# Fused attention and feed-forward kernel: two matrix products split into float32r halves, their weights streamed from DRAM

## Chip, cores and metric

One NeuronCore of a Trainium2 chip. The metric is the device time of one execution of the whole program in microseconds (us), over 32 sequences of 256 tokens with 256 features. Lower is better.

## The reference, cut to what matters

```python
# conditioning: 16-head attention of one sequence to another, 16 features a head (16 softmax rows of 256 keys and one own key)
# then two layers (DEPTH = 2, HEADS = 8, DIM_HEAD = 64, INNER = 512, HID = 682, WINDOW = 128):
h = shift_token(x)                       # second half of the features, one token later
q, k, v = jnp.split(h @ wqkv, 3, axis=-1)
q, k = rotary_xpos(l2norm(q) * qs, l2norm(k) * ksc)
x = x + local_attention(q, k, v) @ wo
h = shift_token(x)
h = (h - mu) / jnp.sqrt(var + 1e-05) * lg + lb
a, g = jnp.split(h @ w1 + b1, 2, axis=-1)
x = x + (a * jax.nn.gelu(g, approximate=False)) @ w2 + b2
# out = x (residual) + the result, all in float32
```

## The kernel before, in words

The sequences go through four streams of steps, each named by a letter in the tables `ORDER`, `HEAD` and `TAIL`: A is the conditioning attention (`CONDITION`), R the q/k products with norm and rotation (`rotate_steps`), S the local attention (`attention_steps`), N the layer norm and the feed-forward part (`feed_forward_steps`). R, S and N run once for each of the two layers. For every engine one string of letters says whose next step comes next. The body string is gone through for passes 3 to 31, 29 times; `HEAD` covers the first three passes and `TAIL` the last ones. In a body pass the steps belong to up to four sequences: A to the newest one, and N of layer 1 to the one three passes older. Each engine takes its steps strictly in this order and waits on semaphores.

Steps that matter here, with their lines before:

- `("qk", (l, t, c))`: two 128x128 by 128x512 products on PE (L1032), then a copy out of PSUM on ACT (L735). Four such steps a layer, in float32. In the trace one float32 product is two records.
- `("mean")`, `("variance")`: sums over features by a matmul with a constant matrix (L1123, L1126); after the variance ACT takes Ln and Exp (L769, L771) and DVE scales the centred rows (L1424). Then `("hidden", (l, f))`: four float32 products of 128x128 by 128x256 for f below 5, two for the last (L1137, L1141), then Gelu on ACT (L781) and the gate on DVE (L1435).
- `("project", n)` of A already uses float32r halves: `products` (L802) forms low x high, high x low and high x high for each of two blocks of the contraction, three records where float32 has two.
- Between `("turn_q")` (L908) and `("score", 0)` (L920) A places its q and k parts in other partitions: SP issues twelve copies of 128 KB and a mask (L526, L536), SBUF to SBUF, and `("score", 0)` waits until they have landed. Copies of 6 KB (`load_maxima`, L547) follow during the scores, and `("prob", 0)` waits for the first.

All weights of both layers lie in SBUF, loaded once by SP after the first sequence's placements (`load_layers`). `b1_products` (L841) and `norm_weights` (L1240) fold the layer norm's scale and shift into the first feed-forward weights and biases.

```python
def products(to, held, moved):
    for k in range(KD):
        for a, b in ((1, 0), (0, 1), (0, 0)):
            last = mm(to, held(k, a), moved(k, b), start=(k == 0 and a == 1),
                      stop=(k == KD - 1 and a + b == 0))
```

## Time and profile before

| | us |
|---|---|
| median of 3 runs | 3502.51 (3501.65 to 3502.88) |
| the profiled execution, its own time | 3504.12 |
| its span, first to last instruction | 3502.3 |
| PE busy | 3421.9 (98%) |
| DVE busy | 2570.0 (73%) |
| ACT busy | 2251.5 (64%) |
| POOL busy | 825.3 (24%) |

Share of the span on the chain that ended last: PE 93%, DVE 3%. The granted TensorE clock is 0.987 of 2.4 GHz on average. DMA moved 99.58 MB, 28 GB/s over the span. A record of PE lasts longer than the step from it to the next one, since matmuls are pipelined: prices of products are taken from start to start.

### The profile page before, as it was taken

To read this page: it belongs to the slowest core of one execution; us is meant where nothing else is said; L and a number is where in the kernel's file an instruction comes from. 1 tells how busy PE (TensorE), PEld (TensorE's weight loads), DVE (VectorE), ACT (ScalarE), POOL (GpSimd) and SP (SyncE) were. 2 spreads that over 40 slices of the span, in tenths; PEclk is the share of its full clock that TensorE was granted. 3 is DMA by queue.
4 is the path that set the end of the run, shared out by engine and by line. 5 is a ranking of instruction groups with operands and counts; after the bars stand their busy time and mean duration, and the time that the engine had idled before them with its cause. 6 is when DMAs were issued, how large, how long until landed. Compare 5 with 4: busy or idle time off the path is not lost.

```text
span 3502.3 us, 58597 instructions
## 1 busy us (share of the span) xinstructions
PE 3421.9 (98%) x20976; PEld 2449.7 (70%) x20976; DVE 2570.0 (73%) x6403; ACT 2251.5 (64%) x5019; POOL 825.3 (24%) x882
## 2 busy tenths in 40 slices
PE   7899999999999999999999999999999999999997
PEld 4567777777777777777777777777777777777665
DVE  4677777777777777777777777777777777777754
ACT  1466766766766766766766766766766766766754
POOL 2122222222222222222222222222222222222201
PEclk7899999999999999999999999999999999999998
DMA  5221111111111111111110111110111110111000
GB/s 151 43 28 18 26 31 32 31 22 16 25 31 31 31 24 15 26 31 31 31 25 14 25 32 31 31 25 14 25 32 31 31 26 13 26 31 25 7 7 10
DMA packets 99200, 99.58 MB, mean 28 GB/s; under 512 B 9569, under 2 KB 97505, under 8 KB 98913
## 3 DMA queue, kind: packets, MB, share of 16 engines
q1 hardware_dynamic: 97552, 93.36, 15.7%
q8 instruction: 171, 2.80, 0.3%
q10 hardware_dynamic: 1360, 2.47, 0.2%
q14 instruction: 117, 0.95, 0.1%
HBM read 36.02 MB, written 8.39 MB: 13 GB/s over the span
## 4 chain that ended last, share of the span: by engine, by line
PE 93%; DVE 3%; issue 1%; ACT 1%; DMA 0%; POOL 0%; SPq 0%; POOLq 0%; DVEq 0%; ACTq 0%
PE ps L1137 16%; PE ps L1032 11%; PE ps L1148 8%; PE ps L802 7%; PE ps L1113 6%; PE ps L1046 6%; PE ps L1081 5%; PE ps L1103 5%; PE ps L1092 5%; PE ps L947 4%; PE ps L920 3%; PE ps L1066 3%; PE ps L937 3%; PE ps L972 2%; PE ps L1141 2%
## 5 line engine op out<-in xcount | busy, mean ns | idle before, releaser
L634 POOL TENSOR_TENSOR inv<-ssq_f,minus_half 128x16 f32<-128x16 f32 x128 | 419.2, 3275 | 933.7 <-DVE ssq_f L1361 933.6
L1137 PE MATMUL ps<-feed_area,w_s 128*128 128x256 f32 x2560 | 610.7, 384 | 3.6 <-DVE feed_area L1424 3.5
L755 ACT ACTIVATE attn_area<-attn_area,f_nb,inv 128x128 f32<-128x128 f32 (+1 forms) x1024 | 546.0, 535 | 61.8 <-DVE f_nb L1389 61.4
L1137 PEld LDWEIGHTS ps<-feed_area,w_s 128*128 128x128 f32 x2560 | 467.3, 191 | 77.4 <-DVE feed_area L1435 15.0
L708 ACT ACTIVATE cond_area<-ps 128x512 f32<-128x512 f32 x512 | 293.7, 592 | 257.8 <-PE ps L937 256.5
L1298 DVE TENSOR_REDUCE c_mx<-ps 128x2 f32<-128x512 f32 x512 | 345.5, 686 | 123.1 <-PE ps L920 121.9
L1385 DVE CUSTOM_DVE_ANT_0 attn_area<-ps,cst 128x128 f32<-128x128 f32 (+1 forms) x1024 | 303.7, 353 | 73.1 <-issue 69.2
L1148 PE MATMUL ps<-feed_area,w_s 128*128 128x256 f32 x1280 | 297.6, 380 | 0.7 <-DVE feed_area L1435 0.6
L746 ACT ACTIVATE attn_area<-ps 128x512 f32<-128x512 f32 x256 | 153.4, 599 | 224.7 <-PE ps L1066 222.8
L1435 DVE SCALAR_TENSOR_TENSOR feed_area<-ps,b_s,feed_area 128x256 f32<-128x256 f32 (+1 forms) x448 | 209.0, 477 | 80.8 <-ACT feed_area L781 72.5
L1148 PEld LDWEIGHTS ps<-feed_area,w_s 128*128 128x128 f32 x1280 | 233.2, 190 | 30.8 <-DVE feed_area L1435 2.1
L1400 DVE TENSOR_TENSOR attn_area<-attn_area,f_inv 128x768 f32<-128x768 f32 x256 | 245.8, 960 | 8.7
L781 ACT ACTIVATE feed_area<-ps,b_s 128x256 f32<-128x256 f32 x320 | 148.2, 472 | 157.8 <-PE ps L1137 156.3
L1032 PE MATMUL ps<-wqkv_s,X_cond 128*128 128x512 f32 x512 | 244.3, 599 | 0.7 <-ACT attn_area L735 0.7
L1032 PE MATMUL ps<-wqkv_s,X_ffn 128*128 128x512 f32 x512 | 241.2, 593 | 2.3 <-DVE X_ffn L1444 1.8
L1113 PE MATMUL ps<-attn_area,wo_s 128*128 128x256 f32 x1024 | 239.7, 382 | 0.9 <-ACT attn_area L762 0.7
L1092 PE MATMUL ps<-cst,attn_area 128*128 128x128 f32 x1536 | 221.3, 277 | 14.4 <-DVE attn_area L1400 7.8
L479 DVE COPY attn_area<-ps 128x384 f32<-128x384 f32 x256 | 141.7, 554 | 100.7 <-PE ps L1092 97.2
L1113 PEld LDWEIGHTS ps<-attn_area,wo_s 128*128 128x128 f32 x1024 | 189.3, 190 | 37.0 <-issue 11.9
L1092 PEld LDWEIGHTS ps<-cst,attn_area 128*128 128x128 f32 x1536 | 175.4, 142 | 55.9 <-issue 51.0
L624 POOL TENSOR_TENSOR cond_area<-cond_area 128x512 bf16<-128x512 f32 x64 | 113.4, 1772 | 412.6 <-DVE cond_area L1285 226.8
L1081 PE MATMUL ps<-attn_area 64*128 64x128 f32 (+1 forms) x2048 | 204.7, 340 | 3.3 <-ACT attn_area L762 1.9
(157 smaller groups left out, 6817.5 us busy)
## 6 DMA issues: line engine op xcount, KB each, us to landing
cond_area<-cond_area SPq DMA_DIRECT2D x384, 128.0 KB, 4.7
res_rows<-in_x SPq DMA_DIRECT2D x32, 256.0 KB, 2.7
out<-res_rows SPq DMA_DIRECT2D x32, 256.0 KB, 2.1
x_rows<-in_x SPq DMA_DIRECT2D x31, 256.0 KB, 2.7
f_rows<-in_side SPq DMA_DIRECT2D x31, 256.0 KB, 3.0
wqkv_s<-in_wqkv SPq DMA_DIRECT2D x2, 1536.0 KB, 8.7
cond_area<-cond_area SPq DMA_DIRECT2D x128, 6.0 KB
w_s<-in_w SPq DMA_DIRECT2D x2, 768.0 KB, 11.4
```

The lines of the kernel that those rows point to most:

```text
L634: nc.gpsimd.tensor_tensor(inv[:, l, t, :], ssq_f[:, l, t, :], minus_half[:, :], ALU.pow).then_inc(SL[l]["inv_norm"], 1)
L708: nc.scalar.activation(cpT[:, u % CPB, :], ps[:, c_bank("prob", u), :], ACT.Exp, scale=float(C_SCALE)).then_inc(S["c_probs"], 1)
L755: nc.scalar.activation(soft[:, h % SOFT, lo:hi], soft[:, h % SOFT, lo:hi], ACT.Exp, bias=f_nb[:, l, q, h:h + 1], scale=inv[:, l, q, h:h + ...
L1032: last = mm(ps[:, R0, :], shifted(X_in[l])[:, k, t * P:(t + 1) * P], wqkv_s[:, l, k, c * INNER:(c + 1) * INNER], start=(k == 0), stop=(k = ...
L1081: last = mm(score_part(h, q), qT[r:r + FDH, p, q * P:(q + 1) * P], kT[r:r + FDH, p, 0:keys], start=True, stop=True)
L1092: last = nc.tensor.transpose(ps[:, t_bank(name, h), c * P:(c + 1) * P], soft[:, h % SOFT, c * P:(c + 1) * P], ident)
L1113: last = mm(ps[:, t_bank(name, 0), m * N:(m + 1) * N], wo_s[:, l, h, m * P:(m + 1) * P], oT[:, h, :], start=(h == 0), stop=(h == HP - 1))
L1137: last = mm(ps[:, N0 + f % 2, c * N:(c + 1) * N], w1_s[:, l, k, lo:lo + P], hn[:, k, :], start=(k == 0), stop=(k == KD - 1))
L1148: mm(ps[:, N0 + m, 0:N], w2_s[:, l, f, m * P:(m + 1) * P], hid[:, f, :], start=(f == 0), stop=False)
L1298: V.tensor_reduce(c_mx[:, :, u], ps[:, c_bank("score", u), :].rearrange("p (q k) -> p q k", q=TILES), AX_X, ALU.max).then_inc(S["c_max"], 1)
L1385: V.tensor_tensor_reduce(out=soft[:, h % SOFT, lo:hi], in0=score_part(h, q), in1=mask[:, lo:hi], scale=1.0, scalar=3 * NEG, op0=ALU.add, o ...
L1400: V.tensor_tensor(both, both, f_inv[:, l, 2 * p:2 * p + 2, 1:4].rearrange("p h (c a) -> p h c a", a=1) .broadcast_to([P, 2, 3, P]), ALU.mu ...
```

## The change

The q/k products and the first feed-forward products go through `products` with float32r halves of both operands. Per layer and sequence the moving or held activations are split by two DVE operations: `x_parts` before the first q/k step, `hn_high` and `hn_low` after the layer norm. The weights' halves (2.1 MB a layer for q/k, 2.84 MB for feed-forward) are twice the size of the weights, so SBUF holds one layer's: both layers' halves are made once, stored in DRAM (`qk_stored`, `w1_stored`), and after each use ACT issues the load of the other layer's: one transfer for q/k, three for feed-forward. The areas for it come from a reused `mix` buffer and from buffers moved in SBUF. All order tables are new.

```diff
+        qk_w, w1_w, qk_early = (nc.alloc_sbuf_tensor_at(name, [P, cols], F32R, offset=at)
+                                for name, cols, at in (("qk_w", 2 * KD * QK, QK_AT), ("w1_w", 2 * KD * W1C, W1_AT),
+                                                       ("qk_early", 2 * KD * QK, W1_AT)))
+        qk_stored = nc.dram_tensor("qk_stored", [DEPTH, P, 2 * KD * QK], F32)
+        w1_stored = nc.dram_tensor("w1_stored", [DEPTH, P, 2 * KD * W1C], F32)
...
+            def keep_qk(l):
+                sp.wait_ge(halves_made, QK_HALVED[l])
+                sp.dma_start(qk_stored[l], (qk_w, qk_early)[l][:, :].bitcast(F32)).then_inc(kept, 16)
+
+            def keep_w1(l):
+                sp.wait_ge(halves_made, W1_HALVED[l])
+                sp.dma_start(w1_stored[l], w1_w[:, :].bitcast(F32)).then_inc(kept, 16)
...
             for i in range(seqs + LAGS):
+                if i == 2:
+                    keep_w1(0)
...
                     place_parts(i)
+                    if i == 1:
+                        keep_w1(1)
+                        tiled(w1_raw, w1[0], w1_loaded)
                     load_maxima(i)
...
# ACT, step qk, after the last copy and the squares
+                        to = streamed_after(l, seq)
+                        if t == TILES - 1 and to is not None:
+                            act.wait_ge(kept, 32)
+                            act.dma_start(qk_w[:, :].bitcast(F32), qk_stored[to]).then_inc(qk_streamed, 16)
# ACT, step hidden, after the Gelu of f = 1, 3 and 5
+                    if f % 2 == 1 and to is not None:
+                        act.wait_ge(kept, 64)
+                        lo, hi = W1_CUTS[f // 2:f // 2 + 2]
+                        act.dma_start(w1_chunk(w1_w, f // 2).bitcast(F32), w1_stored[to][:, 2 * KD * lo:2 * KD * hi]
+                                      ).then_inc(w1_streamed[f // 2], 16)
# PE, step qk
-                    for k in range(KD):
-                        last = mm(ps[:, R0, :], shifted(X_in[l])[:, k, t * P:(t + 1) * P],
-                                  wqkv_s[:, l, k, c * INNER:(c + 1) * INNER],
-                                  start=(k == 0), stop=(k == KD - 1))
+                    last = products(ps[:, R0, :], lambda k, a: x_parts[:, a, k, t * P:(t + 1) * P],
+                                    lambda k, a: qk_halves(qk_w)[:, a, k, c * INNER:(c + 1) * INNER])
# PE, step hidden
-                        pe.wait_ge(SL[l]["normed"], upto(seq, "normed", 1))
+                        pe.wait_ge(SL[l]["normed"], upto(seq, "normed", 3))
...
+                    if f % 2 == 0:
+                        streamed(seq, l, w1_streamed[f // 2])
+                    w, at = w1_halves(w1_w, f // 2), 2 * P * (f % 2)
+                    for c in range(2 if f < HFULL else 1):
+                        lo, hi = at + c * P, at + c * P + (P if f < HFULL else LASTW)
+                        last = products(ps[0:hi - lo, N0 + f % 2, c * N:(c + 1) * N], lambda k, a: w[:, a, k, lo:hi],
+                                        lambda k, a: (hn_high, hn_low)[a][:, k, :])
# DVE, setup: split_qk(0), split_qk(1) in rotation_tables; norm_weights moved to the second sequence
+                        V.tensor_scalar(high, w1_raw[:, k, lo:hi], ln_gs[:, l, k:k + 1], None,
+                                        ALU.mult).then_inc(halves_made, 1)
+                        V.scalar_tensor_tensor(low, w1_raw[:, k, lo:hi], ln_gs[:, l, k:k + 1], high.bitcast(F32),
+                                               op0=ALU.mult, op1=ALU.subtract).then_inc(halves_made, 1)
# DVE, step qk (l, 0, 0)
+                    V.tensor_copy(x_parts[:, 0], shifted(X_in[l])).then_inc(SL[l]["x_halved"], 1)
+                    V.tensor_tensor(x_parts[:, 1], shifted(X_in[l]), x_parts[:, 0].bitcast(F32),
+                                    ALU.subtract).then_inc(SL[l]["x_halved"], 1)
# DVE, step variance, after the scaling
+                    V.tensor_copy(hn_high[:, :, :], hc[:, :, :]).then_inc(SL[l]["normed"], 1)
+                    V.tensor_tensor(hn_low[:, :, :], hc[:, :, :], hn_high[:, :, :].bitcast(F32),
+                                    ALU.subtract).then_inc(SL[l]["normed"], 1)
# setup steps on PE and DVE
-                     (0, "score", 0): b1_products(0), (0, "mean", (0, 0)): b1_products(1),
+                     (1, "score", 0): b1_products(1), (1, "mix", 0): b1_products(0),
-                                   (0, "mix", 0): norm_weights(0), (0, "mean", (0, 0)): norm_weights(1)})
+                                   (1, "score", 0): norm_weights(1), (1, "mix", 0): norm_weights(0)})
```

**First place: PE in a body pass, from the variance product of layer 1 (the row with `mean_w`) to its first hidden product.** `cond_area` rows are score and prob steps of A, `attn_area` rows the local attention's scores; in the change `qk_w` is a q/k step and `hn_high` the first hidden product. Before:

```order
L1126 MATMUL ps<-feed_area,mean_w 128x256
L920 MATMUL ps<-cond_area 128x256 x2
L1081 MATMUL ps<-attn_area 128x256 x2
L1081 MATMUL ps<-attn_area 128x128 x4
L1081 MATMUL ps<-attn_area 128x256 x2
L937 MATMUL ps<-cond_area 128x256 x2
L1137 MATMUL ps<-feed_area,w_s 128x256 x4
```

Of the change:

```order
L1196 MATMUL ps<-feed_area,mean_w 128x256
L1011 MATMUL ps<-cond_area 128x256 x2
L994 MATMUL ps<-cond_area 128x256 x2
L881 MATMUL ps<-qk_w,x_parts 128x512 x6
L1011 MATMUL ps<-cond_area 128x256 x2
L881 MATMUL ps<-hn_high,w_w 128x256
```

The local attention's scores have moved ahead of the variance; a q/k step and one more prob step stand between instead.

**Second place: ACT in a body pass, around the first feed-forward transfer** (`w_w<-w_stored`). `cond_area` is the copy of the turned queries from which the query placements are made; `feed_area` rows with `b_s` are Gelus of layer 0. Of the change:

```order
L740 ACT_TABLE_LOAD
L846 ACTIVATE feed_area<-ps,b_s 128x256
L824 ACTIVATE attn_area<-ps 128x384
L756 ACTIVATE cond_area<-ps 128x512
L824 ACTIVATE attn_area<-ps 128x384
L795 ACTIVATE attn_area<-ps 128x512
L799 ACTIVATE attn_area<-attn_area 128x1024
L846 ACTIVATE feed_area<-ps,b_s 128x256
L857 DMA w_w<-w_stored 128x2048
```

ACT had no transfer in a body pass; now the first of a layer's four is issued five operations behind the query copy.

**Third place: SP in the second pass** (`cond_area` x5, x7 and x4 are placements and maxima of the second sequence). Of the change:

```order
L575 DMA cond_area<-cond_area 16x8x512 x5
L585 DMA cond_area<-key_mask 1x16x256
L575 DMA cond_area<-cond_area 16x8x512 x7
L569 DMA w_stored<-w_w 128x5544
L528 DMA feed_area<-in_w 128x2x1386
L596 DMA cond_area<-cond_area 3x4x256 x4
```

A store of 2.84 MB and a load of 1.4 MB now stand on SP's queue between the placements and the maxima.

## Rows read from the trace of the kernel before

**Rows 1.** The page's part 1: busy us, share of the span, instructions of each engine.

```profile
PE 3421.9 (98%) x20976; PEld 2449.7 (70%) x20976; DVE 2570.0 (73%) x6403; ACT 2251.5 (64%) x5019; POOL 825.3 (24%) x882
```

**Rows 2.** Busy time by stretch: first sequence, ten body passes, the end's start.

```profile
core 0: us, PE busy (x) PEld busy (x) DVE busy (x) ACT busy (x) POOL busy (x), PEclk, DMA share, GB/s
0.00:86.00 86.00, 59.78 (x285) 35.13 (x286) 34.93 (x72) 16.63 (x32) 18.03 (x37) 0.76 0.52 147
...
1611.30:2660.80 1049.50, 1047.21 (x6521) 755.30 (x6520) 796.35 (x1990) 704.60 (x1570) 256.19 (x270) 1.00 0.16 26
...
3290.00:3400.00 110.00, 103.58 (x556) 73.94 (x555) 70.93 (x209) 70.08 (x161) 16.34 (x9) 0.98 0.02 6
```

**Rows 3.** Timeline of PE, float32: start us, us, line, tiles, shapes, records.

```profile
1515.33 1.88 PE L1032 MATMUL ps<-wqkv_s,X_cond 128*128 128x512 f32 x4
1517.05 0.82 PE L1092 MATMUL ps<-cst,attn_area 128*128 128x128 f32 x6
1517.70 1.89 PE L1137 MATMUL ps<-feed_area,w_s 128*128 128x256 f32 x8
1519.43 0.60 PE L908 MATMUL ps<-cst,cond_area 128*128 128x128 f32 x4
```

**Rows 4.** Timeline of PE, products of float32r halves (types print as f32).

```profile
1509.76 0.28 PE L802 MATMUL ps<-in_high,cw_low 128*128 128x256 f32 x1
...
1510.71 0.28 PE L802 MATMUL ps<-in_high,cw_high 128*128 128x256 f32 x1
...
1512.78 0.40 PE L802 MATMUL ps<-cw_low,in_high 128*128 128x512 f32 x1
...
1515.09 0.40 PE L802 MATMUL ps<-cw_high,in_high 128*128 128x512 f32 x1
```

**Rows 5.** Groups of DVE and PE by line: busy us, mean ns | idle before.

```profile
L1279 DVE CAST cond_area<-cond_area 128x512 bf16<-128x512 f32 x32 | 13.7, 427 | 1.1
L1424 DVE TENSOR_TENSOR feed_area<-feed_area 128x512 f32<-128x512 f32 x64 | 44.0, 688 | 7.9 <-ACT feed_area L771 6.4
L841 PE MATMUL ps<-cols,w_s 128*128 128x1 f32 x80 | 10.2, 263 | 0.0
```

**Rows 6.** Timeline, all engines: layer 1's variance product to its first hidden product.

```profile
2083.66 0.60 PE L1126 MATMUL ps<-feed_area,mean_w 128*128 128x256 f32 x2
...
2084.09 0.38 PE L920 MATMUL ps<-cond_area 97*128 97x256 bf16 x2
...
2085.25 0.69 DVE L1424 TENSOR_TENSOR feed_area<-feed_area 128x512 f32<-128x512 f32 x1
...
2085.92 0.39 PE L937 MATMUL ps<-cond_area 100*128 100x256 bf16 x2
...
2086.15 1.03 PE L1137 MATMUL ps<-feed_area,w_s 128*128 128x256 f32 x4
```

**Rows 7.** Timelines of PE and SP: turned queries, placements issued, first score.

```profile
2044.04 0.60 PE L908 MATMUL ps<-cst,cond_area 128*128 128x128 f32 x4
...
2045.30 4.44 SPq L526 DMA_DIRECT2D cond_area<-cond_area  x7
...
2056.50 0.40 PE L920 MATMUL ps<-cond_area 97*128 97x256 bf16 x2
```

**Rows 8.** The placements' line: time from issue to landing.

```profile
DMA to landing us min/median/max: 3.3/4.7/6.6
```

**Rows 9.** Stretches (columns as in rows 2): placements running; weights loading.

```profile
2047.00:2055.00 8.00, 8.00 (x58) 5.61 (x56) 7.45 (x23) 2.38 (x5) 6.30 (x3) 1.00 1.00 105
...
80.00:85.00 5.00, 4.22 (x12) 2.85 (x12) 0.69 (x1) 0.00 (x0) 0.00 (x0) 0.66 1.00 413
```

More of the change, by code:

```diff
@@ L75 @@
 W1C = 2 * HFULL * P + LASTW
+QK = 2 * INNER
+QK_AT = FEED_AT - 4 * 2 * KD * QK
+W1_AT = QK_AT - 4 * 2 * KD * W1C
+W1_CUTS = (0, 4 * P, 8 * P, W1C)
+STAGE = 4160
+QK_HALVED = (8, 10)
+W1_HALVED = (10 + 4 * KD * 3, 10 + 2 * KD * 3)
 ACT_TURNS = (1, 3, 5, 7)
@@ L248 @@
 PER_LAYER = dict(
+    x_halved=2,
     qk=TILES * 2, qk_copied=TILES * 2, squared=TILES, v_out=TILES, v_copied=TILES,
@@ L327, in take @@
                 return self.ap[:, self.at - cols:self.at]
-        front = Area("cond_area", 11776, COND_AT)
+        front = Area("cond_area", 10752, COND_AT)
         attn = Area("attn_area", 11264)
-        feed = Area("feed_area", 4096)
+        feed = Area("feed_area", 4096, FEED_AT)
         in_T, in_low = (nc.alloc_sbuf_tensor_at(name, [P, 2, KD, N], F32R, offset=COND_AT + 4 * front.at
@@ L344, in adaln_ffn_kernel @@
         co_T = front.take(2 * 2 * N).rearrange("p (g c) -> p g c", g=2)
-        mix = front.take(2 * 2 * D).rearrange("p (m c) -> p m c", m=2)
-        attn_c = front.take(TILES * D).rearrange("p (t c) -> p t c", t=TILES)
+        mix = front.take(TILES * D)
+        attn_c = mix.rearrange("p (t c) -> p t c", t=TILES)
         attn_T = co_T[:, 0, :].rearrange("p (k t) -> p k t", k=KD)
@@ L365, in adaln_ffn_kernel @@
         hc = feed.take(KD * N).rearrange("p (k t) -> p k t", k=KD)
+        hn_low, hn_high = (nc.alloc_sbuf_tensor_at(name, [P, KD, N], F32R, offset=FEED_AT + 4 * at)
+                           for name, at in (("hn_low", feed.at), ("hn_high", feed.at + KD * N + 2 * N)))
         hsq = feed.take(KD * N).rearrange("p (k t) -> p k t", k=KD)
@@ L368, in adaln_ffn_kernel @@
         xsum = rstd_s = feed.take(N)
-        hn = feed.take(KD * N).rearrange("p (k t) -> p k t", k=KD)
+        feed.take(KD * N)
         gate = feed.take(2 * N).rearrange("p (b t) -> p b t", b=2)
@@ L402, in adaln_ffn_kernel @@
         turns = area[:, 3072:3072 + C_COLS - C_COS]
+        qk_raw = [area[:, STAGE + l * KD * QK:STAGE + (l + 1) * KD * QK].rearrange("p (k c) -> p k c", k=KD)
+                  for l in range(DEPTH)]
+        w1_raw = feed.ap[:, 0:KD * W1C].rearrange("p (k c) -> p k c", k=KD)
         ps = ctx.enter_context(nc.psum_tensor("ps", [P, 8, 512], F32))
@@ L650, in step, with feed_free @@
                 (cond if name in CONDITIONING else layer)(seq, name, n)
-            run(pool, "Pool", step)
+            def feed_free():
+                pool.wait_ge(halves_made, W1_HALVED[0])
+            run(pool, "Pool", step, {(0, "mean", (0, 0)): feed_free})
         @block.scalar
@@ L662, in _ @@
             load(cwo_s[:, :, :], cwo, wv_loaded)
-            load(w1_s[:, 0], w1[0], w1_loaded[0])
+            for l in range(DEPTH):
+                load(qk_raw[l], wqkv[l][:, 0:QK], qk_loaded)
             def key_biased():
@@ L1208, in values_there, with split_qk @@
                 dve.wait_ge(setup_pool, 14)
+            def split_qk(l):
+                high, low = (qk_halves((qk_w, qk_early)[l])[:, a] for a in range(2))
+                dve.wait_ge(qk_loaded, 32)
+                V.tensor_copy(high, qk_raw[l]).then_inc(halves_made, 1)
+                dve.wait_ge(halves_made, QK_HALVED[l] - 1)
+                V.tensor_tensor(low, qk_raw[l], high.bitcast(F32), ALU.subtract).then_inc(halves_made, 1)
             def rotation_tables():
+                split_qk(0)
+                split_qk(1)
                 dve.wait_ge(turns_loaded, 32)
@@ L1329, in cond @@
                         V.reciprocal(c_r[:, :, :], c_den[:, :, :]).then_inc(S["c_mix"], 1)
-                        V.tensor_tensor(rows(mix[:, 1, :]), o[:, :, :, 0:CDH], rows(mix[:, 0, :]),
+                        V.tensor_tensor(rows(mix), o[:, :, :, 0:CDH], rows(mix),
                                         ALU.add).then_inc(S["c_mix"], 1)
```

209 lines of the change are left out of this document (117 added, 92 removed).

## The prediction, made before the change was timed

> **What bounds the kernel now.** First the busy line of the page: PE is busy 98% of the span, DVE 73%, ACT 64% [rows 1]. A share is an average, so next the busy time by stretch [rows 2]. Ten body passes, from one sequence's first transposes to those ten sequences on, last 1049.50 us and PE is busy 1047.21 of them, at a granted clock of 1.00, which is the 2.4 GHz level. A pass is 104.95 us, and PE waits 0.2 us visibly in it. DVE has 79.6 us of work in a pass and ACT 70.5. So 29 of the 32 passes are as long as PE's instructions are, and whatever shortens these shortens the pass, until another wait ends last. The beginning is different: in the first 86 us PE is busy 59.78 at a clock of 0.76, and there chains of DMA and DVE decide. Near the end (3290 to 3400) PE is still busy 103.58 of 110.
>
> **What the products cost.** PE's records overlap, so I take distances between starts. A float32 q/k step is four records from 1515.33 to 1517.05, 1.72 us; a full hidden step is eight from 1517.70 to 1519.43, 1.73 us [rows 3]. The kernel already has products of float32r halves in the same shapes [rows 4]. Eight distances of 256 columns take 1510.71 - 1509.76 = 0.95 us, 0.119 each; ten of 512 columns take 2.31 us, 0.231 each. So a q/k step becomes 6 x 0.231 = 1.39 us and saves 0.334; there are 32 x 2 x 4 = 256 of them: 85.5 us. A hidden step becomes 12 x 0.1188 = 1.425 and saves 0.305; 320 of them: 97.5 us; the 64 last ones, half as large, give 9.8. Together **192.8 us**, 6.0 in each sequence. The change needs six records for four, but each is a little over half as long.
>
> **What stands against it.**
> - DVE. A split is a copy and a subtraction of 128x512. The nearest rows are a cast from SBUF, 0.427 us, and a two-input operation on SBUF, 0.688 [rows 5]: 1.12 us, four times in a pass, so DVE rises from 79.6 to 84.1 us. ACT issues eight transfers in a pass; SP's seven issues take 4.44 us [rows 7], so 5 us by that price, 75.5 in all. Both stay under a pass of some 100 us: no new bound by work, only by waits.
> - The wait in front of the first hidden product. Before, the chain from the variance product (2083.66) over ACT and DVE ends at 2085.25 + 0.69 = 2085.94, after 2.28 us, and PE, after a score step, the local scores and a prob step, arrives at 2086.15 [rows 6]: 0.2 us to spare. Two more DVE operations make the chain 2.28 + 1.12, with a semaphore or two 3.45. In the new order PE has between them (first place) the variance product 0.43, two prob steps of 0.23 (2085.92 to 2086.15), a score step of the same size and a q/k step of 1.39: 2.51 us. PE waits the rest, **0.9 us a pass** for layer 1. For layer 0 the new order leaves two projections and a q/k step more between, some 4.6 us: nothing there. The bounds are 0 (should PE come late to it for another reason) and 1.2 (with a cast as slow as the subtraction).
> - The placements. Between turned queries and first score lie 12.46 us: SP issues the last seven copies from 2045.30 to 2049.74, landing takes 3.3 to 6.6 us, and the score starts at 2056.50 [rows 7, 8]. The last of seven stands behind the others, so near the long end, with 0.2 us to spare. In these 8 us the DMA engines are wholly busy, though they move only 105 GB/s [rows 9]. The first feed-forward transfer of 1.05 MB is now issued right behind the query copy (second place); at the 413 GB/s of a weight load [rows 9] it takes 2.5 us of the same engines. The new order gives the stretch 0.5 us more PE work by the prices above. Between 0 (the transfer finds gaps) and 2.5 - 0.7 = 1.8 us I take **0.8 a pass**. The other transfers have 24 us or more of PE work before their use.
> - The beginning. Halving q/k takes DVE 2 x 4 x 1.12 = 9 us in the first sequence, where it is idle 51 of 86 us [rows 2]; that is covered by the wait for placements, and costs its 9 us if that shrinks. Halving the feed-forward weights takes 5.4 x 1.12 = 6 us a layer and stands, with the bias products (44 records of 263 ns at most [rows 5], moved, not added), in front of the second sequence's first score and its mix. On SP 4.26 MB are put between placements and maxima (third place), 10.3 us at 413 GB/s. Bounds are 0 and 25 us; I take **14**. At the end each split adds 1.1 us where little else is left, 0 to 9 us; PE is nearly full there, so 0.
>
> **The sum.** A pass goes from 104.95 to 104.95 - 6.0 + 0.9 + 0.8 = 100.6 us. From the profiled execution's own 3504.1 us (span 3502.3 and 1.8 around it): 3504.1 - 192.8 + 29 x 1.7 + 14 = 3374.6. The median of the runs is 1.6 lower: **3373 us**, 3.7% faster.
>
> **Rivals.**
> - *PE takes it all.* If the chain and the transfers hide (PE waits elsewhere first, DVE is early), nothing is added: 3502.5 - 192.8 = 3310. For it: 0.2 us of wait a pass now, with everything else as tight. Against: the 2.51 us against 3.45 above leave PE no way round.
> - *The placements come late by a whole transfer.* The trace shows the engines full at a quarter of their load rate [rows 9], so they, not the bytes, are short; every byte of the transfer then goes before the last placement. The score waits 2.5 instead of 0.8 us: 3373 + 29 x 1.7 = 3422. It decides as soon as the transfer starts before the last placement is under way. The Trainium skill says in "DMA: Bandwidth & Descriptors", section "Queues, rings and completion order", that each engine takes turns between the queues it has work for, a packet at a time. That rule speaks for this rival, since the transfers come on another queue with longer packets; no run here shows two queues at once in a body pass.
> - *Slower: the weights come late.* From the fourth hidden step of layer 0 on three transfers (1.05, 0.74 and 2.1 MB, 3.9 together) must land before layer 1's first q/k product, some 24 us of PE work later by the prices above. At 413 GB/s they need 9.4 us. At the 105 GB/s that the engines reach under placements they need 37, 13 us late in each pass: 3373 + 29 x 13 = 3750. The change breaks even at 4.5 us late (129.5 / 29), which is 3.9 MB in 28.5 us, 137 GB/s. Against it: placements fill about 16 us of a pass (DMA share 0.16 [rows 2]), and most of these are over before.
> - *The halves cost more than in the projections*, so that the change gains nothing: the rows are for the same shapes on the same engine, so I give it almost nothing.
>
> **How the numbers follow.** My forecast has 0.62 with 3340 to 3410 of its own; PE takes it all 0.16; late placements 0.16; late weights 0.06. A range from 3310 to 3430 leaves out the late weights, half of the first rival and a part of the second, 2 in 10. Faster by over 0.2% (7 us, about what a measurement of this kernel can tell from no change): the first three and a little of the last's edge, 0.93; within: 0.02; slower: 0.05.
>
> **What would show it.** PE busy over 97% in body passes of 99 to 102 us; distances of 0.119 and 0.231 us in the new products; about 0.9 us of PE idle before layer 1's first hidden product, released by the subtraction on DVE; PE idle before the first score, released by a DMA, between 0 and 2 us. Granted clock 1.00 in the passes. Wrong would be: a pass over 103 us, an idle time released by the weight transfers, or DVE busy over 95% of a pass.

## The result: slower by 0.6%, and the profile after

The changed kernel takes **3522.1 us** (median of 6 runs, 3514.7 to 3540.7), the kernel before 3503.2 (6 runs, 3501.7 to 3505.7): a ratio of **1.0061, interval 1.0036 to 1.0087**. The forecast was 3373 with a range of 3310 to 3430 and a chance of 0.05 for slower. It was wrong, and by 149 us.

The profiled execution after is the longest of the six (3540.7, mean granted clock 0.973; the shortest, 3514.7, has 0.979), so a pass of it is longer than one of the median run, by 0.7 us if all of the 18.6 us between them lie in the 27 passes defined below (an estimate). Its page, part 1 and part 4 (the chain that ended last), against [rows 1]:

```profile
PE 3330.0 (94%) x22896; PEld 2550.6 (72%) x22896; DVE 2747.5 (78%) x6683; ACT 2249.0 (64%) x5019; POOL 825.9 (23%) x882
...
PE 69%; DVE 12%; DMA 9%; SPq 4%; ACT 3%; issue 2%; POOL 0%; DVEq 0%; POOLq 0%; ACTq 0%
```

PE's work did become less, though by far less than the 192.8 us of the forecast, and it is no longer busy 98% of the span: the placements' copies have 9% of the chain. The busy times by stretch answer to [rows 2] (the first four sequences, then ten body passes; columns as there):

```profile
3.90:90.00 86.10, 55.10 (x240) 29.08 (x240) 39.15 (x71) 16.82 (x32) 13.44 (x22) 0.68 0.51 149
90.00:187.00 97.00, 79.42 (x459) 55.15 (x459) 62.24 (x142) 34.04 (x81) 15.00 (x22) 0.75 0.41 128
187.00:273.90 86.90, 76.63 (x511) 56.86 (x512) 67.39 (x143) 47.15 (x103) 22.99 (x25) 0.96 0.30 74
273.90:378.10 104.20, 100.78 (x713) 77.78 (x712) 84.71 (x208) 70.28 (x157) 25.69 (x27) 1.00 0.43 121
...
1008.30:2065.34 1057.04, 1020.54 (x7122) 788.30 (x7121) 848.70 (x2071) 703.27 (x1570) 256.81 (x270) 0.99 0.43 120
```

Before, the same four sequences took 81.7, 77.8, 83.5 and 104.9 us: the beginning is 26.0 us longer, 19.2 of them in the second sequence. In these ten passes PE is busy 102.1 us of a pass (104.7 before) and idle 3.7 (0.2 before). What it waits for in them (us in total, times, longest):

```profile
PE ps L994 <- DMA cond_area<-cond_area: 20.4, 10, 4.2
PE ps L881 <- DVE hn_low L1530: 11.9, 20, 0.9
PE ps L881 <- DVE in_low L1342: 1.6, 10, 0.2
PE ps L1011 <- DMA cond_area<-cond_area: 0.9, 2, 0.5
```

L994 is the score step, which waits for the placements; L881 the products, here the first hidden product, which waits for the low half.

From the fifth sequence's first transpose to the thirty-second's there are 27 passes. I call their mean **the pass**: 104.94 us before ((3185.5 - 352.1) / 27), 105.19 after ((3218.4 - 378.1) / 27). All of the 36.2 us between the two profiled spans (3502.3 and 3538.5) is then placed: 26.0 in the beginning, 27 x 0.25 = 6.8 in the body, 3.4 at the end. So two questions: why does a pass gain nothing where 4.3 us were forecast, and why are the beginning and the end 29.4 us longer? The 14 of the forecast are not all that stands against these: by its own sum 30 of the 192.8 us saved lie outside the 27 passes, so that beginning and end together should have been some 13 us shorter (14 + 2 x 1.7 - 30).

### The profile page after: what moved, and what is told of

Its sections match the earlier page's. It is cut to its first block, busy times and chain, and to the rows that moved or that the text cites. A ratio compares the mean times of both kernels' runs of the same rounds, so it can differ in the third digit from the quotient of the medians.

```text
span 3538.5 us, 63215 instructions
## 1 busy us (share of the span) xinstructions
PE 3330.0 (94%) x22896; PEld 2550.6 (72%) x22896; DVE 2747.5 (78%) x6683; ACT 2249.0 (64%) x5019; POOL 825.9 (23%) x882
## 4 chain that ended last, share of the span: by engine, by line
PE 69%; DVE 12%; DMA 9%; SPq 4%; ACT 3%; issue 2%; POOL 0%; DVEq 0%; POOLq 0%; ACTq 0%
PE ps L881 18%; DMA cond_area<-cond_area 9%; PE ps L1215 7%; PE ps L1116 6%; PE ps L1183 6%; PE ps L1162 5%; PE ps L1173 4%; PE ps L1021 4%; SPq L575 4%; PE ps L994 3%; PE ps L1136 3%; PE ps L1151 3%; PE ps L1011 3%; PE ps L1046 2%; DVE attn_area L1485 2%
## 5 line engine op out<-in xcount | busy, mean ns | idle before, releaser
L881 PE MATMUL ps<-hn_high,w_w 128*128 128x256 f32 (+1 forms) x2816 | 597.9, 295 | 43.2 <-DVE hn_low L1530 41.7
L881 PEld LDWEIGHTS ps<-hn_high,w_w 128*128 128x128 f32 (+1 forms) x2816 | 462.7, 191 | 92.8 <-DVE hn_low L1530 64.3
L881 PE MATMUL ps<-qk_w,x_parts 128*128 128x512 f32 x1536 | 420.6, 410 | 6.8 <-ACT attn_area L795 3.5
L881 PE MATMUL ps<-hn_low,w_w 128*128 128x256 f32 (+1 forms) x1408 | 401.1, 285 | 0.0
L881 PEld LDWEIGHTS ps<-qk_w,x_parts 128*128 128x128 f32 x1536 | 278.0, 192 | 63.3 <-ACT attn_area L795 5.2
L1215 PE MATMUL ps<-feed_area,w_s 128*128 128x256 f32 x1280 | 300.3, 382 | 0.5 <-DVE feed_area L1540 0.5
L994 PE MATMUL ps<-cond_area 97*128 97x256 bf16 x1024 | 210.0, 289 | 80.5 <-DMA cond_area<-cond_area 63.7
L881 PEld LDWEIGHTS ps<-hn_low,w_w 128*128 128x128 f32 (+1 forms) x1408 | 269.5, 191 | 0.1
L1215 PEld LDWEIGHTS ps<-feed_area,w_s 128*128 128x128 f32 x1280 | 233.1, 190 | 41.5 <-issue 12.1
L1162 PE MATMUL ps<-cst,attn_area 128*128 128x128 f32 x1536 | 233.4, 281 | 13.2 <-DVE attn_area L1500 12.7
L520 DVE COPY attn_area<-ps 128x384 f32<-128x384 f32 x256 | 141.7, 553 | 101.0 <-PE ps L1162 100.6
L1183 PEld LDWEIGHTS ps<-attn_area,wo_s 128*128 128x128 f32 x1024 | 185.9, 191 | 41.4 <-issue 11.9
```

The costliest lines, as they stand in the source:

```text
L994: last = mm(ps[:, c_bank(name, n), q * N:(q + 1) * N], cQT[0:PACK, u, q * P:(q + 1) * P], cKT[0:PACK, u, :], start=True, stop=True)
L1162: last = nc.tensor.transpose(ps[:, t_bank(name, h), c * P:(c + 1) * P], soft[:, h % SOFT, c * P:(c + 1) * P], ident)
L1183: last = mm(ps[:, t_bank(name, 0), m * N:(m + 1) * N], wo_s[:, l, h, m * P:(m + 1) * P], oT[:, h, :], start=(h == 0), stop=(h == HP - 1))
L1215: mm(ps[:, N0 + m, 0:N], w2_s[:, l, f, m * P:(m + 1) * P], hid[:, f, :], start=(f == 0), stop=False)
```

## Experiments on the transfers

Transfers and placements meet. One pass of the changed kernel, timelines of SP (placements), ACT (the first feed-forward transfer) and PE (the first score):

```profile
1442.31 4.73 SPq L575 DMA_DIRECT2D cond_area<-cond_area  x7
...
1443.78 0.34 ACTq L857 DMA_DIRECT2D w_w<-w_stored  x1
...
1456.38 0.39 PE L994 MATMUL ps<-cond_area 97*128 97x256 bf16 x2 [2.20 <-DMA cond_area<-cond_area]
```

The DMA view of 1445 to 1447 and of 1449 to 1451 (queue: packets, MB, share of the 16 engines; q1 is SP's queue, q10 ACT's):

```profile
q10 hardware_dynamic: 54, 0.44, 72.0%
q1 hardware_dynamic: 8, 0.00, 2.6%
...
q1 hardware_dynamic: 226, 0.21, 105.2%
q10 hardware_dynamic: 10, 0.02, 8.9%
```

Where most of the transfer runs, SP's queue moves 8 packets in 2 us; when all but ten of its records are gone, 226. The seven placements of this pass land after 3.3, 9.0 and 9.9 us (min, median, max), against 3.4, 5.1 and 6.5 for the seven of [rows 7] before.

The wait costs more than its own time. Two passes of the changed kernel, each with a wait of 1.8 us for the placements, and two stretches behind the score above (columns as in [rows 2]):

```profile
1114.01:1218.39 104.38, 101.04 (x714) 77.82 (x713) 84.75 (x208) 70.39 (x157) 25.68 (x27) 1.00 0.42 121
1746.05:1852.24 106.19, 102.48 (x714) 79.14 (x712) 84.95 (x208) 70.39 (x157) 25.68 (x27) 0.98 0.43 119
...
1457.40:1460.80 3.40, 3.40 (x16) 2.97 (x15) 1.69 (x5) 0.49 (x2) 0.00 (x0) 0.51 0.29 123
1460.80:1464.20 3.40, 3.40 (x26) 2.71 (x26) 2.99 (x6) 1.22 (x3) 0.00 (x0) 0.99 0.00 0
```

In 13 of the 27 passes the granted clock falls to the 1.2 GHz level at the wait or soon behind it, for 3.4 us (once 6.8), and the same instructions keep PE busy 102.4 us instead of 101.0. These passes take 106.39 us on average, the 14 that kept the clock 104.08.

**No transfers** (no_streams). Both layers use whatever halves lie in SBUF.

```diff
 def streamed_after(l, seq):
+    return None
...
 def streamed(seq, l, loaded):
+    return
```

> Leaves out: the weight transfers inside the loop, so both layers of both kinds work with the halves that happen to lie in SBUF. Theory A (the first feed-forward transfer lies on the DMA engines beside the placements): the idle time of PE before the first score, 2.1 us a pass in the changed kernel and 0.8 more in the four steps behind it, goes to under 0.2; a pass falls from 105.2 to about 102.4, the total by 29 x 2.8 = 81 us to about 3441, 0.982 of before. Rival B (the placements are issued late, because the new order puts the turned queries and the scores too close): the idle time stays at 2 to 3 us, the total at 3515 to 3530.

Measured: 3474.4 us, ratio 0.9916 (0.9903 to 0.993), pass 103.13. The wait for the placements is gone (a pass's seven land after 5.1 us, median, 6.4 the longest), but a pass gains 2.06, not 2.8: with the score in time, the next wait on DVE ends last. The clock stays at the 2.4 GHz level in all 27 passes. PE's waits in ten passes of it:

```profile
PE ps L883 <- DVE hn_low L1532: 12.0, 20, 0.9
PE ps L1164 <- DVE attn_area L1502: 5.7, 10, 0.6
PE ps L883 <- DVE in_low L1344: 1.6, 10, 0.2
PE ps L996 <- DVE c_mx L1388: 1.5, 10, 0.2
```

So the transfers cost 2.06 us a pass of the traced execution: 1.43 of it is idle time, 0.63 the fallen clock. Without any of them a pass would still be only 1.8 us shorter than before. (By the medians the whole run gains 47.7 us, between the two traces 65.9.)

**Transfers elsewhere.** w1_late issues all three of layer 1's feed-forward transfers behind the Gelu of layer 0's last hidden step (the expectations say gate):

```diff
-if f % 2 == 1 and to is not None:
+if f == HFULL and l == 0 and to is not None:
+    for c in range(3):
...
+if f % 2 == 1 and l == 1 and to is not None:
```

> Computes everything; layer 1's three feed-forward transfers are all issued behind layer 0's last gate instead of behind the second, fourth and last. Theory A: like the run without transfers, since what is moved out of the placements' time is the one transfer that lies in it; the wait before the first score goes to 0.2 or less, nothing is late at layer 1 (24 us of PE work lie between), pass 102.4, total about 3441 to 3450. Rival B: no change, 3515 to 3530. Rival C (the q/k transfer and the maxima take the transfer's place in the queue of trouble): the first score is in time, but the first prob step or layer 1's first product waits 1 to 3 us for a DMA, total 3470 to 3520.

Measured: 3543.9 us, 1.0113 (1.0099 to 1.0127), pass 105.15. Rival C, with a total above its 3470 to 3520. The score is in time, and the short copies of the maxima (6 KB each) are late instead. Of PE's waits in ten passes:

```profile
PE ps L1018 <- DMA cond_area<-cond_area: 14.4, 10, 2.0
```

L1018 is this kernel's prob step. The trouble moved with the transfers. So spread puts two of them behind the Gelu of the fourth hidden step (placements landed) and the third behind the last step of layer 0's feed-forward (first maxima landed):

```diff
+if l == 0 and to is not None and f == 3:
+    for c in range(2):
...
+elif name == "rest" and l == 0 and streamed_after(l, seq) is not None:
+    lo, hi = W1_CUTS[2:4]
...
```

> Computes everything; layer 1's first two feed-forward transfers are issued behind layer 0's fourth gate (some 27 us into a pass, when the placements have landed) and the third behind the last step of layer 0's feed-forward, some 50 us into the pass, behind the first maxima. In the run with all three behind the last gate the wait before the first score was gone, but 1.6 us stood before the first prob step instead. Theory A2 (each short copy that SP issues while a weight transfer runs is late by about the rest of that transfer; only where the transfers lie decides): both waits are gone, the pass is that of the run without transfers, 103.1 to 103.4, the total 3470 to 3480, 0.992 of before. Rival A3 (3.9 MB in a pass cost something wherever they lie): the pass stays at 104.5 to 105.2 and some other wait on a DMA shows, total 3510 to 3540.

Measured: 3491.6 us, **0.9962 (0.9951 to 0.9974)**, pass 103.30: A2. The same transfers, 9.9 MB in a pass, cost 0.2 us instead of 2.06, and the clock falls in no pass. The total is 12 us under the kernel before: 27 x 1.64 gained in the passes, 28 lost in the beginning and 5 at the end.

**Half the transfer** (half_first) leaves half of the first transfer where it was and moves the other half behind the Gelu of the fourth hidden step, as a measure of the dose:

```diff
+if f == 3 and l == 0 and to is not None:
+    act.dma_start(w1_chunk(w1_w, 0)[:, KD * W1_CUTS[1]:2 * KD * W1_CUTS[1]].bitcast(F32),
...
+if f == 1 and to is not None:
+    for c in range(2 - (l == 0)):
...
-if f % 2 == 1 and to is not None:
+elif f % 2 == 1 and to is not None:
```

> Computes everything; of the 1.05 MB transfer that is issued between the query copy and the last placements only one half is issued there, the other behind the fourth gate. Theory A2 (while the transfer runs the placements hardly move, so they are late by its length): PE's wait before the first score falls from 2.0 us a pass to about 0.4 (half of the transfer's 3.2 us less), the pass from 105.2 to about 103.6, the total by some 45 us to about 3478. Rival A4 (the queues share the engines fairly, and the wait is the price of any second queue with work there): the wait falls by less than a third, to 1.4 or more, total 3505 or more.

Measured: 3487.5 us, **0.9949 (0.9934 to 0.9964)**, pass 103.29. The placements of a pass now land after

```profile
DMA to landing us min/median/max: 3.4/6.5/7.9
```

and PE's wait for them in ten passes is

```profile
PE ps L1003 <- DMA cond_area<-cond_area: 1.0, 2, 0.8
```

0.1 us a pass instead of 2.0, and the clock falls in no pass. Landing has a dose: 5.1 us (median) without the transfer, 6.5 with half of it, 9.0 with all (as the median over 27 passes 5.1, 6.5 and 8.7). A4 falls.

The Trainium skill ("DMA: Bandwidth & Descriptors", section "Queues, rings and completion order") has each engine serve the queues in turn, a whole packet of typically some 9 to 17 descriptors at a time. This transfer is 128 records of 8 KB, 8 for each engine: with one descriptor for a record that is less than such a packet (an estimate from the page's figure), and by that rule an engine may finish its share before the other queue has its turn. The trace agrees between 1445 and 1447, 8 against 54 records above; it does not tell the engines apart, and between 1447 and 1449 both queues move (105 and 70).

## Experiments on the halves

**The low half used later** (low_last). The products take both terms with the high half first.

```diff
-pe.wait_ge(SL[l]["normed"], upto(seq, "normed", 3))
+pe.wait_ge(SL[l]["normed"], upto(seq, "normed", 2))
...
+for b in range(2):
+    if f == 0 and c == 0 and b == 1:
+        pe.wait_ge(SL[l]["normed"], upto(seq, "normed", 3))
```

> Computes everything; the hidden products take both products with the high half of the activations first and wait for the low half only then, 4 records of 0.119 = 0.475 us later. Theory D (the split on DVE stands in PE's way): PE idle before the first hidden product falls by 0.475 us in either layer, from 1.03 to 0.55 and from 0.48 to 0; a pass falls by 0.9, the total by 27 us to about 3495. Rival E (PE only arrives earlier at the wait for the placements): the idle time moves there, the total stays at 3515 to 3525.

Measured: 3515.2 us, 1.0033 (1.0021 to 1.0046), pass 104.37: 0.82 less between the traces, about as D said. But the intervals of the two versions overlap, the clock falls in 5 passes instead of 13, and the passes that kept it are only 0.47 shorter (103.61 against 104.08). Part of that is that PE waits less for the placements, 12.0 instead of 20.4 us in ten passes. With the transfers out of the way it should show what it brings by itself, and late_both and spread_low have it together with w1_late and with spread.

> The late transfers and the late low half together, everything computed. If A and D hold and add up: 2.8 + 0.9 a pass, 29 x 3.7 = 107 us, total about 3415, 0.975 of before. By B and E nothing: 3515 to 3530.

> The same placing of the transfers and the late use of the low half, which alone took 0.8 us from a pass (105.2 to 104.4). By A2 and D together: pass 102.3 to 102.6, total 3445 to 3455, 0.985 of before, a version faster than both kernels. If the wait for the low half is hidden behind the next one (maximum on DVE before the second score), the low part brings less: 103, total 3465.

late_both: 3548.7 us, 1.0125, pass 105.44, no gain over w1_late. spread_low: 3491.7 us, 0.9961 (0.9948 to 0.9974), pass 103.29 against 103.30 of spread: nothing. So the wait for the low half is not what bounds the pass once the placements are in time. If DVE's work were, taking more of it away should help. spread_no_low leaves out all four subtractions; the products take the high half for the low one:

```diff
-V.tensor_tensor(x_parts[:, 1], shifted(X_in[l]), x_parts[:, 0].bitcast(F32),
-                ALU.subtract).then_inc(SL[l]["x_halved"], 1)
...
-V.tensor_tensor(hn_low[:, :, :], hc[:, :, :], hn_high[:, :, :].bitcast(F32),
-                ALU.subtract).then_inc(SL[l]["normed"], 1)
```

> The version with spread transfers, without the subtractions that make the low halves of the activations (four of 0.69 us in a pass); the products take the high half in the place of the low one, so PE's records are as many as before. Theory D2 (with the transfers out of the way DVE's chains are what PE waits for: 2.1 us a pass of idle time released by DVE, and the late use of the low half brought nothing, since the next wait on DVE took it): the pass falls from 103.3 to 101.0 to 101.8, the total from 3492 by 45 to 65 us to about 3435. Rival P (PE itself is the bound there and the waits only move): pass 102.6 or more, total 3470 or more.

Measured: 3469.4 us, 0.9894 (0.988 to 0.9909), pass 102.63: 0.67 us of the 2.76 taken away. Rival P, at the edge of its numbers (102.6, 3470). The wait for the low half is gone (11.9 us in ten passes of spread); the one for the softmax scaling stays (5.5 there), and one for ACT is new:

```profile
PE ps L1173 <- DVE attn_area L1508: 5.7, 10, 0.6
PE ps L892 <- ACT attn_area L795: 2.2, 10, 0.2
```

**A change of kind inside a step** (between). A product step that stands between other work takes 1.48 to 1.52 us from its start to the next (1.61 to 1.63 in front of steps of 64 rows or columns), one that follows or precedes another product step 1.39 (q/k) or 1.41 (hidden). Is a tenth lost at each change between products of halves and other work?

```diff
+if c == 1 and f >= 1:
+    nc.tensor.transpose(ps[:, N0 + f % 2, N:N + P], ident, ident)
```

> Adds one float32 transpose of 128x128 (0.109 us by itself) between the two halves of each full hidden step but the first, its output overwritten at once. Theory S (where TensorE changes between float32r products and other work it loses about 0.1 us, which the distances inside a block do not show): a step of layer 1 that stands alone, 1.50 us now, takes 1.50 + 0.109 + 0.1 = 1.71. Rival (the extra tenth at the end of a step is only the way starts are recorded, and nothing is lost): 1.61. In total, 8 steps of 32 sequences: 54 us or 28 us if PE were the only bound.

Measured (one run, 3536.6 us, pass 104.84): the steps grew by 0.11 to 0.15 us, median 0.12; one of 1.50 became 1.62. The transpose cost its own 0.109 and next to nothing for two more changes of kind. Theory S falls. That a pass with 0.9 us more PE work was no longer does not say what bounds it: the clock falls in 2 of these 27 passes and in 13 of the changed kernel's, and the passes that kept it take 104.60 us against 104.08.

## Experiments on the order

before_new_order is the kernel before with nothing but the changed kernel's order of steps in the body.

```diff
 ORDER = dict(
     PE=((53, 19, 23, 0),
-        "ASARSRARNRARSANSARSAASSARSSRNASSARSNASRSNSSAAANARAASASSNASSSNANAARSAAANSSAANRAASRRAANRSARAANASASNSSR"
+        "ASARSRARNRARSASASNAASRSANSRSSASRSNARSNSASSRAANASNASARASRSSASNASANASASAANRAANRASASRRNAARAASNSSAAARSAN"
...
```

> The kernel before with nothing but the changed kernel's order of steps in the loop's body (its products in float32, all weights in SBUF). Theory O (the order itself costs nothing, or very little): PE stays busy and a pass takes 104.9 to 105.2 us, total 3500 to 3512. Rival O2 (the new neighbours of steps cost PE time, of which the changed kernel shows some 1.5 us a pass in steps that it did not touch): pass 106 to 106.5, total 3535 to 3550.

Measured: 3539.5 us, **1.0097 (1.0082 to 1.0112)**, pass 106.20. Rival O2. Ten passes of it, with hardly a visible wait, beside 1047.21 busy of 1049.50 before [rows 2]:

```profile
992.17:2054.43 1062.26, 1058.79 (x6521) 755.05 (x6520) 796.62 (x1990) 704.02 (x1570) 249.78 (x270) 1.00 0.16 26
```

The same 652 records in a pass take 1.16 us more of PE, and the pass 1.26. Where, from the distances between the starts of steps: a step takes 0.09 us more when the next one is of another layout (64-row scores and weigh, 32-column value, rest). A prob step is 0.22 us, but 0.31 before a value or scores step; a score step 0.22, but 0.31 before weigh; a hidden step 1.73, but 1.82. The new order has more such neighbours (all prob steps of a pass: 3.98 us before, 4.54 now); the whole 1.26 was not added up step by step. A score step (L920), a prob step (L937) and one of 64 rows in before_new_order:

```profile
1489.92 0.38 PE L920 MATMUL ps<-cond_area 97*128 97x256 bf16 x2
1490.14 0.38 PE L937 MATMUL ps<-cond_area 100*128 100x256 bf16 x2
1490.45 1.58 PE L1081 MATMUL ps<-attn_area 64*128 64x256 f32 x16
```

Is that a price that need not be paid? Three versions of the changed kernel run under the old order, in which only the steps with DVE's split of a layer's input are moved up (below, old_plain's line for DVE); a fourth, old_but_dve, keeps the new order on DVE:

```diff
     DVE=((55, 20, 25, 0),
-        "AANRRSSRRRAASSANSAASASSNSARSSRSSNNSAAASAASSSNASRRANARAANSRSRSAARSARSRARANNSAANARNAAAASSANSSRAASSASNN"
+        "ANRSRRASARSAANSSRAASSSSAARSSRASNNSSNAAAASASSSNASSNARAAASNRRARRAASASRAARRNSNSASNRAAANAAAANSRSASAAAASS"
...
```

> The changed kernel with the loop body's order of the kernel before on all four engines; only the two steps in which DVE now splits a layer's input are moved up in DVE's order (they did nothing there before). Everything computed. Theory O2 (the new order is a cost of 1.26 us a pass by itself): the pass falls from 105.2 to about 104, the total by 29 x 1.26 = 37 us to about 3486. Rival O3 (the new order buys the splits and the transfers their time): the waits for the low half and for the placements grow by as much or more, the pass is 105 or more, the total 3515 or more.

> The old order as above, and only half of the first feed-forward transfer issued between the query copy and the placements (which alone took the pass from 105.2 to 103.3). Everything computed. If order and transfers add up (O2 and A2): pass 102.0, total 3487 - 37 = 3450. By O3: 103.3 or more, total 3485 or more.

> The old order and the spread transfers (first two behind the fourth gate, third behind the last step of layer 0's feed-forward). O2 and A2: pass 102.0, total 3492 - 37 = 3455. If in the old order the fourth gate lies later or the maxima earlier, so that transfers meet the maxima again, one wait of 1 to 2 us before a prob step shows: total 3480 to 3500.

> As old_moved, but with the new order on DVE; PE, ACT and POOL have the old one. If the 1.26 us are a matter of which steps stand beside each other on PE: as old_moved, pass 102.0, total about 3450. If DVE's order has to fit PE's: waits released by DVE grow by 1 us a pass or more, total 3480 or more.

Measured: 3848.3 us (1.0978, pass 115.70), 3831.5 (1.0938), 3824.8 (1.0918) and, with the new order on DVE alone, 4218.1 (1.2023). The first three are no fair test, since in them DVE reaches the split late. Of PE's waits of old_plain from 1500 to 2600:

```profile
PE ps L881 <- DVE x_parts L1446: 82.8, 19, 8.4
```

What they do show is what one DVE step in the wrong place can cost: in each pass of old_plain a wait of up to 8.4 us and a fall of the clock, and a pass 10.5 us longer than the changed kernel's. A fairer test moves four of DVE's steps so that the splits come about where the new order has them (against old_plain):

```diff
     DVE=((55, 20, 25, 0),
-        "ANRSRRASARSAANSSRAASSSSAARSSRASNNSSNAAAASASSSNASSNARAAASNRRARRAASASRAARRNSNSASNRAAANAAAANSRSASAAAASS"
+        "ANRSRRASRRASAANSSAASSSSAARSSRASNNSSNAAAASASSSNASSNARAAASNRRARRAASASRAARRNSNSRASNRAAANAAAANSSASAAAASS"
...
```

> The changed kernel under the old order on all engines, with four of DVE's steps moved up so that either layer's input is split where the new order splits it (before the next sequence's input copies, and behind layer 0's last residual). Everything computed. Theory O2 (the new order is a cost of 1.26 us a pass by itself): the wait of 8.4 us is gone, pass about 104, total about 3486. Rival O3 (the new order buys the splits and transfers their time): some 1.26 us or more of other waits released by DVE or a DMA, pass 105.2 or more, total 3520 or more.

> The same with only half of the first feed-forward transfer before the placements. O2 and A2: pass about 102.0, total about 3450, the fastest version of all. O3: 103.3 or more, total 3487 or more.

Measured: 3602.2 us, 1.0272 (1.0256 to 1.0288), pass 106.82; with the half transfer 3579.2 us, 1.0212 (1.0195 to 1.0229), pass 106.15. Rival O3. Under the old order PE waits for DVE's softmax scaling (L1171 is the transpose of the probabilities), ten passes of old_early_half:

```profile
PE ps L1171 <- DVE attn_area L1509: 33.6, 48, 1.9
PE ps L890 <- DVE hn_low L1539: 8.7, 10, 0.9
```

3.4 us a pass, where half_first under the new order has 0.42. So the new order costs a pass 1.26 us with the old operations, and with the halves it saves 2.9 (106.15 - 103.29) against this version of the old one: it is better for them than the old order. Whether a third order would save as much without the 1.26 was not tried.

## Experiments on the beginning

In the first sequence PE waits once for 9.0 us, for the maxima that DVE makes after it has halved the q/k weights; in the second it spends 12 us on the products with the norm's shift, 44 records a layer (before, one layer's 6.3 us stood in the first sequence and the other's 4.7 in the second). The timeline of PE:

```profile
49.30 1.21 PE L994 MATMUL ps<-cond_area 97*128 97x256 bf16 x4 [9.01 <-DVE c_mx L1386]
...
107.31 4.90 PE L921 MATMUL ps<-cols,feed_area 128*128 128x1 f32 x44
...
164.77 7.22 PE L921 MATMUL ps<-cols,feed_area 128*128 128x1 f32 x44
```

**Halving behind the maxima** (qk_later).

```diff
 def rotation_tables():
-    split_qk(0)
-    split_qk(1)
...
+(0, "mix", 0): halve_qk
```

> Computes everything; the 7.0 us in which DVE halves the q/k weights of both layers stand behind the first sequence's last maximum (where DVE waits 10.4 us) instead of before its first maximum. Theory H (that halving is on the path of the beginning): PE's wait of 9.0 us before the fifth score step of the first sequence falls to about 2, the second sequence starts near 83 instead of 90 us, the total falls by 5 to 7 us to about 3516. Rival (the first sequence ends with other waits, the maxima or the prob steps): its start stays within 2 us of 90, the total at 3520 to 3525.

Measured: 3524.1 us, 1.0066 (1.0045 to 1.0087); the second sequence starts at 89.2 instead of 90.0. By its numbers the rival holds; the wait that theory H named is 2.0, but another took its place. (The 0.8 us are no measured gain: the first sequence, the same code in both, takes 84.0 us in low_last and 88.3 in spread.) PE's waits from 30 to 92, and POOL's timeline:

```profile
PE ps L1003 <- POOL m_parts L675: 4.6, 1, 4.6
```

```profile
63.30 2.25 POOL L673 TENSOR_TENSOR m_parts<-m_rest,ones 128x8 bf16<-128x8 f32 x1
```

The same POOL operation takes 0.20 us in the changed kernel; here it lies beside DVE's halving (61.9 to 69.0).

**No shift products** (no_b1).

```diff
-for c in range(W1T):
-    m = P if c < W1T - 1 else LASTW
...
+last = mm(ps[0:P, N0 + 1, l * W1T:(l + 1) * W1T], w1_raw[:, 0, 0:P], ln_bs[:, l, 0:1].broadcast_to([P, W1T]),
+          start=True, stop=True)
```

> Leaves out the products that fold the layer norm's shift into the first feed-forward bias: one record a layer instead of 44 in the second sequence (7.2 us a layer). Theory B (these products and the halving of the weights are what makes the second sequence's stretch 97 us instead of 78): the stretch falls by 8 to 14 us to 83 to 89, the total by as much, to about 3511. Rival B2 (PE then waits for DVE's halving at the same places): it falls by less than 4 us, the total stays at 3518 or more.

Measured: 3520.8 us, 1.0041 (1.0027 to 1.0055); the second stretch is 92.6 instead of 97.0 us. Between the two theories: 12 us of PE work taken away give 4.4, just over what B2 allows and far from the 8 to 14 of theory B. The rest of the 19.2 is not settled; it was not tried without DVE's 13.9 us of halving there, nor can I say how much belongs to the clock (0.75 granted in that stretch, 0.87 before).

## Why the prediction was wrong

By its own sum for a pass, against the ladder of runs (each rung a run of its own; another way through the runs would share the total out differently):

| | forecast | measured |
|---|---|---|
| order alone, with the old operations (104.94 to 106.20) | not priced | +1.26 |
| products of halves with their splits (to 103.13) | -6.0 + 0.9 = -5.1 | -3.07 |
| transfers (to 105.19) | +0.8 | +2.06 |
| together | -4.3 | +0.25 |

- *Whatever shortens PE's instructions shortens the pass, until another wait ends last.* The rule was right; it was applied as if nothing else stood close behind. PE had 0.2 us of visible wait a pass under an order that suits the old step lengths: with shorter products it waits 3.4 us for DVE's scaling. The forecast took the new order as given and free. That was the first failed step: **the order was never priced**, though it could have been read that neighbours matter, since the projections' steps of twelve records took between 1.52 and 1.70 us in the trace before. Measured, it is 1.26 a pass.
- *The products, 192.8 us.* The distances inside a step were as forecast: in the lines of PE's timeline below, 8 from 1488.45 to 1489.39, 0.118 each. But the step's first distance is 0.22 (1488.11 to 1488.33), and the whole step 1.51 (to 1489.62) instead of 1.425. So all product steps of a pass of no_streams take 28.4 us, not 8 x 1.39 + 10 x 1.425 + 2 x 0.71 = 26.8; most stand between other work. Against before_new_order PE's busy time fell by 4.85 us a pass (105.88 to 101.03 in no_streams), not by 6.0. The term was too large by about 1.1; which instruction takes it is open, since the run made for it (between) showed no loss at a change of kind. The rest of this row's 2.0 is waits: PE is idle 2.1 us a pass in no_streams and 0.3 in before_new_order, where 0.9 was forecast.

```profile
1488.11 0.38 PE L881 MATMUL ps<-hn_high,w_w 128*128 128x256 f32 x1 [0.85 <-DVE hn_low L1530]
1488.33 0.28 PE L881 MATMUL ps<-hn_low,w_w 128*128 128x256 f32 x1
1488.45 0.40 PE L881 MATMUL ps<-hn_high,w_w 128*128 128x256 f32 x2
...
1489.39 0.28 PE L881 MATMUL ps<-hn_low,w_w 128*128 128x256 f32 x1
...
1489.62 0.62 PE L881 MATMUL ps<-qk_w,x_parts 128*128 128x512 f32 x2
```

- *The wait in front of the first hidden product, 0.9 for layer 1, 0 for layer 0.* Measured 1.2 for both (0.85 and 0.34): right for layer 1, and layer 0 was not free. There the cast took 1.27 us instead of the 0.43 of [rows 5], in 29 of the 32 sequences, beside a POOL operation:

```profile
1434.85 1.55 POOL L680 TENSOR_TENSOR cond_area<-cond_area 128x512 bf16<-128x512 f32 x1 [3.72 <-DVE cond_area L1367]
...
1435.41 1.27 DVE L1528 CAST hn_high<-feed_area 128x512 fp32r<-128x512 f32 x1
```

  The wait mattered less than its size: delaying the need brought nothing once the placements were in time.
- *The placements, 0.8.* 2.04 of visible wait in the ten passes, 2.06 for the pass. That the two agree is chance: the wait took the place of others, so that idle time grew by 1.43, and 0.63 came from the fall of the clock, which the forecast put at nothing ("Granted clock 1.00 in the passes"). The term was mis-sized: the rival "late by a whole transfer" had the mechanism of the wait, and with it 2.5 a pass; I chose the middle of my bounds instead. The trace before already had the engines full under the placements [rows 9]; with no free share there was no ground for assuming gaps.
- *The beginning, 14.* 26.0. One failed step was "covered by the wait for placements": the first score started at 39.67 and DVE began to halve at 39.74, so the halving stood behind that wait and not in it. That concerns the first sequence, which is 4.4 longer; of the 19.2 in the second the cause stays open but for the 4.4 of the shift products. With the end the forecast is 42 us off here (29.4 longer, not 13 shorter), as against 123 in the passes (27 x 4.55).
- *The end, 0.* 3.4.
- *Slower: the weights come late at layer 1.* Nothing waits for a weight transfer: 3.9 MB had their time, as argued. The slower outcome came by another way, from several terms at once, which the chance of 0.05 left out.

Of the signs named, PE busy 96.5% of ten passes (over 97 was forecast) and a pass over 103 said wrong, and so did the clock, whose mean of 0.99 hides the 13 passes in which it fell; the 0.9 us before layer 1's hidden step (0.85) and the distances said right, the idle time before the first score (2.04, up to 2 was named) nearly so; idle time released by weight transfers and DVE over 95% did not show.

The fastest version found that computes everything is half_first: 0.9949 of the kernel before (0.9934 to 0.9964), with spread (0.9962) inside its interval.

## What to carry to other kernels

Where a written-out order keeps an engine full, price the new order by itself (run it with the old operations) before pricing what it carries. A large transfer on another queue delayed the short copies issued around it by 3 to 4 us here, so ask of each transfer which small copies it lands among; moving half a megabyte by some 11 us took 1.9 us from a traced pass of 105 (34.6 us from the median time). Look at the granted clock pass by pass: with the clock fallen behind a wait of 1.8 us, PE took 1.4 us longer for the same instructions, and a mean of 0.99 does not show that. And a chain that is "covered by a wait" is covered only if its engine can start before that wait ends.

## What the runs showed that I had not expected

- Score, prob and hidden steps were 0.09 us longer in front of steps of another layout of rows or columns; with 652 records and 0.3 us of waits a pass, order alone made 104.94 us into 106.20.
- Two queues do not share the engines evenly: 54 records of 8 KB against 8 of the other queue in 2 us, and landing times of 5.1, 6.5 and 9.0 us for no, half and the whole transfer of 1.05 MB.
- POOL operations of 128x8 took 0.20 us alone, and 1.06 to 2.25 beside DVE's copies and subtractions of 2048 elements a partition; each of these ended 0.05 to 0.06 us after the DVE operation beside it.
- The granted clock fell to the 1.2 GHz level in 13 of 27 passes at the wait for the placements, and in no pass of no_streams, spread and half_first.
